# Last batch's moving tiles start 16 columns further, W's first pieces are passed by halves, the last half is added by single chunks

**Trace summary.** One profiled execution on the slowest core, in us unless ns is written; L12 is line 12 of the kernel. 1 busy time (PEld: TensorE's weight loads), 2 busy tenths in 40 slices (PEclk: granted clock), 3 DMA queues, 4 the chain that ended last, 5 costly groups with the idle time before them and its releaser, 6 DMA issues.

```text
span 283.7 us, 4398 instructions
## 1 busy us (share of the span) xinstructions
PE 278.7 (98%) x1699; PEld 225.3 (79%) x1699; DVE 201.8 (71%) x234; ACT 112.5 (40%) x166; POOL 15.0 (5%) x46
## 2 busy tenths in 40 slices
PE   8999999999999999999999999999999999999994
PEld 5999999997766885888588758857885887588994
DVE  0052200077598999699789969996998798699975
ACT  0001301196786532734274355427432742442300
POOL 7600030000000000000000000000000000000000
PEclk9999999999999999999999999999999999999999
DMA  7999999999991066849967993999399769636668
GB/s 241 404 407 395 399 413 412 373 398 417 418 419 70 39 259 234 358 151 405 400 231 258 425 386 136 373 393 395 137 379 409 267 211 398 281 148 249 267 237 285
DMA packets 19303, 88.52 MB, mean 312 GB/s; under 512 B 2378, under 2 KB 4818, under 8 KB 11474
## 3 DMA queue, kind: packets, MB, share of 16 engines
q1 hardware_dynamic: 16128, 85.15, 76.8%
q10 hardware_dynamic: 3154, 3.09, 3.3%
HBM read 54.60 MB, written 33.55 MB: 311 GB/s over the span
## 4 chain that ended last, share of the span: by engine, by line
PE 98%; DVE 0%; DVEq 0%; issue 0%
PE bank_out L693 16%; PE bank_h L770 11%; PE bank_h L771 10%; PE bank_h L772 10%; PE bank_out L730 10%; PE bank_out L732 10%; PE bank_out L731 10%; PE bank_e L755 10%; PE bank_e L693 1%; PE bank_l L706 1%; PE bank_l L693 1%; PE bank_h L693 1%; PE bank_r L693 1%; PE bank_h L699 1%; PE bank_r L790 1%; PE bank_h L783 1%
## 5 line engine op out<-in xcount | busy, mean ns | idle before, releaser
L433 ACT ACTIVATE x_hi<-x_ring 128x1024 fp32r<-128x1024 f32 (+1 forms) x72 | 68.9, 965 | 63.5 <-PE bank_h L772 63.0
L535 DVE TENSOR_TENSOR x_lo<-x_ring,x_hi 128x1024 fp32r<-128x1024 f32 (+1 forms) x72 | 78.8, 1103 | 9.3 <-ACT x_hi L433 8.7
L628 DVE TENSOR_TENSOR x_ring<-bank_out,x_ring 128x1024 f32<-128x1024 f32 (+1 forms) x71 | 78.5, 1107 | 1.7 <-PE bank_out L732 1.3
L770 PE MATMUL bank_h<-x_hi,m_hi 128*128 128x512 f32 (+1 forms) x144 | 53.5, 372 | 0.0
L771 PE MATMUL bank_h<-x_lo,m_hi 128*128 128x512 f32 (+1 forms) x144 | 52.7, 366 | 0.0
L772 PE MATMUL bank_h<-x_hi,m_lo 128*128 128x512 f32 (+1 forms) x144 | 52.6, 366 | 0.0
L730 PE MATMUL bank_out<-wh_hi,bw_hi 128*128 128x512 f32 (+1 forms) x143 | 52.5, 367 | 0.0
L731 PE MATMUL bank_out<-wh_lo,bw_hi 128*128 128x512 f32 (+1 forms) x143 | 52.4, 366 | 0.0
L732 PE MATMUL bank_out<-wh_hi,bw_lo 128*128 128x512 f32 (+1 forms) x143 | 52.4, 366 | 0.0
L770 PEld LDWEIGHTS bank_h<-x_hi,m_hi 128*128 128x128 f32 x144 | 27.1, 188 | 11.2 <-issue 5.9
L693 PE MATMUL bank_out<-pt,w_ring 128*128 128x136 f32 x288 | 34.5, 279 | 0.0
(11 more groups left out here) (96 smaller groups left out, 188.7 us busy)
## 6 DMA issues: line engine op xcount, KB each, us to landing
x_ring<-xT SPq DMA_DIRECT2D x32, 1024.0 KB, 7.8
outT<-x_ring SPq DMA_DIRECT2D x28, 1024.0 KB, 5.0
w_ring<-W SPq DMA_DIRECT2D x30, 512.0 KB, 10.8
outT<-x_ring SPq DMA_DIRECT2D x12, 256.0 KB, 2.7
x_ring<-loraB ACTq DMA_DIRECT2D x8, 128.0 KB, 10.2
la<-loraA ACTq DMA_DIRECT2D x8, 128.0 KB, 13.1
x_ring<-BwT SPq DMA_DIRECT2D x1, 1024.0 KB, 11.6
pt<-PT SPq DMA_DIRECT2D x3, 272.0 KB, 8.9
```

What stands on the lines that cost most here:

```text
L433: act.activation(out, in_, ACT.Copy).then_inc(done, 1)
L535: dve.tensor_tensor(out, a, b, ALU.subtract).then_inc(done, 1)
L628: dve.tensor_tensor(x, out_banks(u, j), x, ALU.add).then_inc(v_out, 1)
L770: mm(h, m_hi[:, c, :], hi, start=(c == 0), stop=False)
```

**Timings so far.**

| what | value |
|---|---|
| time, median of 3 runs | 286.4 us (285.7 to 286.55) |
| profiled execution: time, span | 285.52 us, 283.7 us |
| granted TensorE clock | 1.00 (2.4 GHz) |
| PE busy | 278.7 us (98%), 1699 matmul records |
| PEld / DVE / ACT / POOL busy | 79% / 71% / 40% / 5% |
| chain that ended last | PE 98% |
| DMA | 88.52 MB, mean 312 GB/s |

**Reference program.**

```python
base_out = jnp.einsum('bti,oi->bto', x, W) + b
lora_out = jnp.einsum('btr,bro->bto', jnp.einsum('bti,bir->btr', x, A), Bm)
y = base_out + lora_out * 2                  # A, Bm: lora_As, lora_Bs of the batch's slot
logits = jnp.einsum('bsd,ed->bse', y, route_w)
topk_v, topk_idx = jax.lax.top_k(logits, 1)
route_weight = jax.nn.one_hot(topk_idx[..., 0], 8) * topk_v
h = jnp.einsum('bsd,erd->bser', y, A_ffn)    # 8 experts, rank 16
out = jnp.einsum('bser,eor->bso', route_weight[..., None] * h, Bw)
return x + out
```

**Change tried.** Three things. (1) For units of 256 tokens the tiles x_hi, x_lo, wh_hi and wh_lo are written and read at columns 16 to 271 of their 512-column rows, instead of 0 to 255; whole units are as before. (2) The first four pieces of W are loaded and multiplied in two passes: the first two of four rows of pieces 0, 1, 2, 3, then the second two rows of each; before, piece 0 was in two blocks, piece 1 in two halves, pieces 2 and 3 whole. (3) In the last unit each output chunk has a semaphore count and an add of its own, all go to bank_out, and stores are of two chunks each, the last one too (256 KB, by SyncE; before, two of 128 KB on two queues).

```diff
--- before.py
+++ after.py
@@ -170,7 +170,7 @@
         d_slots, d_bias, d_bw, d_lb, d_la0, d_la = (sem(n) for n in ("d_slots", "d_bias", "d_bw", "d_lb", "d_la0", "d_la"))
         d_pt = [sem(f"d_pt{i}") for i in range(NPT)]
         d_head = [sem(f"d_head{h}") for h in range(NHEAD)]
-        d_w_half = sem("d_w_half")
+        d_w_half = [sem(f"d_w_half{n}") for n in range(1, OPEN)]
         d_w = [sem(f"d_w{i}") for i in range(WRING)]
         d_x = [sem(f"d_x{i}") for i in range(XRING)]
         d_out = [sem(f"d_out{i}") for i in range(XRING)]
@@ -196,6 +196,11 @@
 
         HELD = [2] * (NU - 1) + [3]
 
+        def split_at(nt):
+
+            first = SHIFT if nt < T else 0
+            return slice(first, first + nt)
+
         def pt_chunk(c):
 
             if c >= WO:
@@ -250,6 +255,7 @@
             whole = x_ring[:, first:first + NQ, :].rearrange("p (f q) (c t) -> p f (q c) t", f=parts, t=UNITS[b][2])
             return whole[:, :, c, :]
 
+        SHIFT = 16
         WARM_UP = 8
         LB_AT = 6
         BW_AT = 19
@@ -277,9 +283,9 @@
                 return bank_out[j % 2][:, :, :]
             return bank_out[j // 2 % 2][:, j % 2, :].rearrange("p (i t) -> p i t", i=2)
 
-        def last_banks(i):
-
-            return bank_h[:, 0:UNITS[-1][2]] if i == 1 else out_banks(NU - 1, NP2 - 1)[:, 0, :]
+        def last_bank(c):
+
+            return bank_out[c // 2 % 2][:, c % 2, 0:UNITS[-1][2]]
 
         def pairs_added(u, j):
 
@@ -289,14 +295,15 @@
                 return NP2 * u - 1 + j // 2
             return NP2 * u + j - 3
 
-        def store_single(eng, i):
-
-            u, j = NU - 1, NP2 - 1
+        def store_last(eng, c0, c1, t0, t1):
+
+            u = NU - 1
             nt = UNITS[u][2]
-            at = 2 * nt * j % PIECE + i * nt
-            k = x_piece(u, j)
-            eng.wait_ge(v_out, NP2 * NU - 1 + i + 1)
-            eng.dma_start(outT[k, :, at:at + nt], x_ring[:, k % XRING, at:at + nt]).then_inc(d_last, 16)
+            at = nt * c0 % PIECE + t0
+            end = nt * (c1 - 1) % PIECE + t1
+            k = x_piece(u, c0 // 2)
+            eng.wait_ge(v_out, NP2 * u + c1)
+            eng.dma_start(outT[k, :, at:end], x_ring[:, k % XRING, at:end]).then_inc(d_last, 16)
 
         def store_pair(eng, u, j):
 
@@ -314,14 +321,14 @@
                 if n > WRING:
                     sp.wait_ge(t_w, n - WRING + 1)
                 blk, part = ORDER[n]
-                if n == 0:
-                    for h in range(NHEAD):
-                        sp.dma_start(head_sb[:, h, :], head[h]).then_inc(d_head[h], 16)
-                elif n == 1:
-                    sp.dma_start(w_ring[:, n, 0:WO // 2, :], W[blk, part, :, 0:WO // 2, :]).then_inc(d_w_half, 16)
-                    sp.dma_start(w_ring[:, n, WO // 2:WO, :], W[blk, part, :, WO // 2:WO, :]).then_inc(d_w[n], 16)
-                else:
-                    sp.dma_start(w_ring[:, n % WRING, :, :], W[blk, part]).then_inc(d_w[n % WRING], 16)
+                sp.dma_start(w_ring[:, n % WRING, :, :], W[blk, part]).then_inc(d_w[n % WRING], 16)
+
+            def load_open(h):
+                sp.dma_start(head_sb[:, h, :], head[h]).then_inc(d_head[h], 16)
+                for n in range(1, OPEN):
+                    blk, part = ORDER[n]
+                    o = slice(h * HO, (h + 1) * HO)
+                    sp.dma_start(w_ring[:, n, o, :], W[blk, part, :, o, :]).then_inc(d_w_half[n - 1] if h == 0 else d_w[n], 16)
 
             def load_x(k):
                 slot = k % XRING
@@ -337,8 +344,11 @@
                 sp.dma_start(outT[k], x_ring[:, k % XRING, :]).then_inc(d_out[k % XRING], 16)
 
 
-            for n in range(NWP):
-                load_w(n)
+            for h in range(NHEAD):
+                load_open(h)
+            for n in range(OPEN - 1, NWP):
+                if n >= OPEN:
+                    load_w(n)
                 if n in PT_AFTER:
                     k = PT_AFTER[n]
                     c0, c1 = PT_PARTS[k]
@@ -357,14 +367,16 @@
                 store(k)
                 if k >= LAG and k - LAG + XRING < NPIECES:
                     load_x(k - LAG + XRING)
-            for u in range(NB - 1, NU):
+            for u in range(NB - 1, NU - 1):
                 for j in range(NP2):
-                    if u < NU - 1 or j % 2 == 0:
-                        store_pair(sp, u, j)
-            store_single(sp, 1)
+                    store_pair(sp, u, j)
+            nt = UNITS[-1][2]
+            for j in range(1, NP2 - 1, 2):
+                store_last(sp, 2 * j, 2 * j + 2, 0, nt)
+            store_last(sp, C - 2, C, 0, nt)
             for s in range(XRING):
                 sp.wait_ge(d_out[s], 16 * len(range(s, LAST, XRING)))
-            sp.wait_ge(d_last, 16 * (NP2 * (NU - NB + 1) + 1))
+            sp.wait_ge(d_last, 16 * NP2 * (NU - NB + 1))
 
         @block.gpsimd
         def _(pool):
@@ -449,7 +461,7 @@
                 elif g >= SRING:
                     act.wait_ge(t_main, g - SRING + 1)
                 x_landed(act, x_piece(u, j))
-                copy(x_hi[:, g % SRING, :, 0:nt], x_pair(u, j), a_xhi)
+                copy(x_hi[:, g % SRING, :, split_at(nt)], x_pair(u, j), a_xhi)
 
             act.wait_ge(g_zero, ZEROED)
             for n in range(NWB):
@@ -524,10 +536,10 @@
                 act.wait_ge(v_wh, u + 1)
                 if u >= 2:
                     act.wait_ge(t_out, NP2 * (u - 1))
-                copy(wh_hi[u % 2][:, 0:nt], wh[:, t0:t0 + nt], a_wh)
-            for j in range(1, NP2 - 1, 2):
-                store_pair(act, NU - 1, j)
-            store_single(act, 0)
+                copy(wh_hi[u % 2][:, split_at(nt)], wh[:, t0:t0 + nt], a_wh)
+            last_nt = UNITS[-1][2]
+            for j in range(0, NP2, 2):
+                store_last(act, 2 * j, 2 * j + 2, 0, last_nt)
 
         @block.vector
         def _(dve):
@@ -548,7 +560,7 @@
                 elif g >= SRING:
                     dve.wait_ge(t_main, g - SRING + 1)
                 dve.wait_ge(a_xhi, g + 1)
-                sub(x_lo[:, g % SRING, :, 0:nt], x_pair(u, j), x_hi[:, g % SRING, :, 0:nt], v_xlo)
+                sub(x_lo[:, g % SRING, :, split_at(nt)], x_pair(u, j), x_hi[:, g % SRING, :, split_at(nt)], v_xlo)
 
             dve.memset(warm[:, :], 0.0).then_inc(v_warm, 1)
 
@@ -620,7 +632,7 @@
                 dve.wait_ge(a_wh, u + 1)
                 if u >= 2:
                     dve.wait_ge(t_out, NP2 * (u - 1))
-                sub(wh_lo[u % 2][:, 0:nt], wh[:, t0:t0 + nt], wh_hi[u % 2][:, 0:nt], v_whlo)
+                sub(wh_lo[u % 2][:, split_at(nt)], wh[:, t0:t0 + nt], wh_hi[u % 2][:, split_at(nt)], v_whlo)
 
             def add_x(u, j):
                 x = x_pair(u, j)
@@ -659,45 +671,56 @@
                 if u >= 1:
                     for j in range(NP2 - HELD[u] + 1, NP2):
                         add_x(u - 1, j)
-            for j in range(NP2 - 1):
-                add_x(NU - 1, j)
-            for i in range(2):
-                x = x_pair(NU - 1, NP2 - 1)[:, i, :]
-                dve.wait_ge(t_out, NP2 * NU - 1 + i + 1)
-                dve.tensor_tensor(x, last_banks(i), x, ALU.add).then_inc(v_out, 1)
+            for c in range(C):
+                x = x_pair(NU - 1, c // 2)[:, c % 2, :]
+                dve.wait_ge(t_out, NP2 * (NU - 1) + c + 1)
+                dve.tensor_tensor(x, last_bank(c), x, ALU.add).then_inc(v_out, 1)
 
         @block.tensor
         def _(pe):
             mm = pe.matmul
 
+            def w_rows(n, o0, o1):
+
+                blk, part = ORDER[n]
+                for i in range(2):
+                    bank = w_banks(blk)[i][0][:, 0:PN] if len(w_banks(blk)) == 2 else w_banks(blk)[0][0][:, i, 0:PN]
+                    for o in range(o0, o1):
+                        k = part * WO + o
+                        for p in range(NPT):
+                            if blk == 0 and i == 0 and k == PT_PARTS[p][0]:
+                                pe.wait_ge(d_pt[p], 16)
+                        last = mm(bank, w_chunk(n, o, i), pt_chunk(k), start=(k == 0), stop=(k == C - 1))
+                return last
+
+            def w_open(h):
+
+                for n in range(OPEN):
+                    if n == 0:
+                        pe.wait_ge(d_head[h], 16)
+                    elif h == 0:
+                        pe.wait_ge(d_w_half[n - 1], 16)
+                    else:
+                        pe.wait_ge(d_w[n], 16)
+                    last = w_rows(n, h * HO, (h + 1) * HO)
+                    if h == NHEAD - 1:
+                        last.then_inc(t_w, 1)
+
             def w_piece(n):
 
                 blk, part = ORDER[n]
                 if part == 0 and blk >= OPEN:
                     pe.wait_ge(v_m, M_LOTS[blk - OPEN if blk < OPEN + 2 else blk - 2])
-                cuts = {0: range(0, WO + 1, HO), 1: (0, WO // 2, WO)}.get(n, (0, WO))
-                for o0, o1 in zip(cuts, cuts[1:]):
-                    if n == 0:
```

(34 more changed lines are left out.)

**After the run.** New time over old: 0.9972, so close to no change.

| | before | after |
|---|---|---|
| median time, 12 executions each | 286.27 us (285.6 to 286.74) | 285.39 us (285.02 to 285.82) |
| ratio after / before | | 0.9972, 95% interval 0.9962 to 0.9982 |
| profiled execution: time, span | 285.52, 283.7 us | 285.68, 283.9 us |
| PE busy, matmul records | 278.7 us, 1699 | 278.8 us, 1699 |
| granted TensorE clock | 1.00 | 1.00 |

The kernel is 0.9 us faster (0.5 to 1.1 us by the interval). The profiled executions do not show it: the one of before (285.52 us) was quicker than all twelve timed ones (285.6 us and more), the one of after (285.68 us) slower than the median of its kernel. So the two spans must be cut into stretches.

What follows compares the result with a forecast made beforehand. The prediction took TensorE, busy 98% of the span, to bound the kernel. From 286.4 us it took off 0.5 for the start and 1.0 for the shifted tiles, with zero for the tail: 284.9 us, range 283.4 to 286.5 us.

Steps and rivals of the forecast that it cites:

- TensorE bounds the kernel throughout: Whole kernel: TensorE is busy 98% of the span and, once started, has no recorded wait.
- The shifted tiles: 256-column matmuls of the two 256-token units: aligned start saves 5 ns on each of 192, 1.0 us in all.
- The start: First W pieces: passing four by halves should keep loads ahead of TensorE, gaining 0.5 us of about 0.65 us lost.
- The tail: After the last matmuls: single adds save about 0.2 us, the larger last store costs perhaps 0.2 us; counted as zero.
- The way to the other side: 256-column matmuls and last store: shifted start costs 5 ns per matmul, store lands 0.5 us later, giving 287.4 us.
- over 0.3%: Whole kernel: outcome of being faster by over 0.3%, given chance 0.60.
- the band of 0.33: Whole kernel: outcome of a time within 0.3% of before, given chance 0.33.

**Why the time came out 0.5 us above the forecast, but inside its range.**

The time fell from 286.27 to 285.39 us, by 0.9 us (0.5 to 1.1), and by 1.0 us (0.7 to 1.5) when both kernels were timed again. Only one cause of it is seen in traces: the 256-token tiles that start 16 columns further shortened the last batch from 38.31 to 37.94 us, 0.37 us, and the same 0.3 to 0.4 us is there in all five traces with that shift and in none of the five without. The second is an estimate: in the times of 183 executions the two-pass start is worth about 0.24 us on average. Together that is about 0.6 us. The rest, 0.3 to 0.4 us, is not explained by any stretch of a trace. How the starts fell in the compared executions is one candidate: worked back from the times, the steady part began at 35.45 us on average in the twelve executions of before and at 34.94 us in the twelve of after, 0.51 us apart instead of 0.24. That the two parts give more together than alone is another, and was not ruled out.

- **TensorE bounds the kernel throughout.** Right. From its steady part (the first W blocks behind the opening four) to the last batch it took 206.3 to 206.4 us in all ten traces, so that a gain at the start or in the last batch went to the end. The end added noise of its own: from the last matmul on it took 4.14 to 4.37 us.
- **The shifted tiles, forecast at 1.0 us (5 ns for each of 192 matmuls, a share of the 13 ns by which the pitch of 0.120 us exceeded 256 columns at 2.4 GHz).** The direction was right and the size was not. The pitch fell to 0.1177 us, and the last batch by 0.37 us: about 2 ns each. This was the largest error of the sum, 0.6 us. The forecast said that no row decided the size and took 5 of the 13 ns; most of the excess, 11 ns, is there with the tiles shifted too. With the tiles 128 columns further instead of 16 the last batch took 38.30 us, as before, so the place matters and not the mere distance from column 0. The Trainium skill ("TensorE: Matmul & The Clock Gate", "Wait — 56ns, not 53.3ns?") gives the distance of two warm matmul starts as the columns at 2.4 GHz plus about 2.5 ns; an estimate from it for 256 columns is 0.109 us, and these fp32r matmuls do not agree, with 0.120 and 0.1177 us.
- **The start, forecast at 0.5 us.** About half of it by the estimate, and by itself not clear of nothing: with the two-pass start alone the kernel took 285.94 us beside 285.91, and 285.75 beside 285.88 when timed again. The forecast said that the loads would stay ahead of TensorE once it had 0.93 us of work for each 256 KB. In three of the five traces with the two-pass start they did, to within 0.1 us; in the other two TensorE stood about 0.5 us before the first half of the fourth piece, which landed 5.64 and 5.20 us after its issue. What the forecast left out is TensorE's own pace at the start. In eight of ten traces the first W matmuls ran at the lower level of its clock, 0.227 us a record instead of 0.116, and lost 0.2 to 1.1 us by it, whatever the loads did; two executions of the kernel with the two-pass start alone differ by 0.7 us by this only. The loss of 0.65 us that the forecast read from one trace of before was a loss to loads, as it said, but that trace is one of the two in which the full clock came before the first W matmul. Starts with the old loading lay from 34.71 to 35.95 us in five traces.
- **The tail, forecast at zero.** Right, by its parts: with the single adds the last add began 0.06 us after the last matmul instead of 0.26 us; TensorE waited 0.1 us for the fourth chunk's bank in the last unit, which the forecast had not seen; from the last matmul to the end it took 4.14 to 4.28 us in four traces with single adds, 4.21 to 4.37 us in six with pairs. Without the single adds the changed kernel took 285.41 us, with them 285.39 and 285.13 us. The kernel before with the single adds and nothing else took 286.19 us beside 285.91 (ratio 1.0017, 1.0007 to 1.0027), which no stretch of its trace explains and which was not run again.
- **The way to the other side, a shifted start that costs time.** The forecast put it at 287.4 us, which its own range (up to 286.5 us) left out. Not seen: 64 bytes gave 2 ns and 512 bytes nothing.

The forecast of 284.9 us had 0.6 us too much from the shift and 0.25 us too much from the start; the tail was as said. From the first median of before (286.27 instead of 286.4 us) the sum with the measured terms is 285.7 us, and 285.39 us was measured. That the measured time lies nearer to the forecast than this sum has no step of the forecast behind it; it is luck. The gain of 0.28% fell just short of the "over 0.3%" to which the forecast gave its largest chance, 0.60; it lies in the band of 0.33.

**What to carry to other kernels.**

Where matmuls follow one another without a wait, the distance of their starts over a dozen records is the number to read; a nanosecond or two there shows in one trace, while twelve timed executions could not tell 0.4 us from nothing. Cut the span at fixed places before comparing two profiles: here the profiled execution of the faster kernel was the longer one, because its full clock came at 4.95 us instead of 4.03. Before a loss at the start is called a wait for a load, read the pitch of the records in it: evenly spaced starts at twice the usual pitch are a slow clock, and a single gap is a wait. In a chain of waits that merges sixteen records both look the same. And take the spread of the start over several executions before pricing it.

**What was not expected of the hardware.**

- A moving fp32r tile of 256 columns that begins 64 bytes into its 2 KB row is read at a pitch of 0.1177 us; at 0 or 512 bytes the pitch is 0.120 us. It held in all five traces with the shift by 16. Why was not tried, nor were other places.
- The full clock of TensorE came 3.75 to 6.56 us into the span in ten traces, with the same eight warm-up matmuls from 1.00 us on. Until then a record of the first W matmuls took 0.227 us instead of 0.116, and the profile printed a granted clock of 1.00 all the same. With the waits for loads this spreads the beginning of the steady part by 1.4 us (34.54 to 35.95 us), more than the whole change gives.
- VectorE's adds of 256 columns follow each other 0.34 us apart (sixteen from 274.97 to 280.44 us) though each is recorded with 0.41 us: records of one engine overlap.
